# Ordering the products of a split-precision projection by the half they read

### Which function is being tuned?

```python
h = _layernorm(x, axis=-1) * (1 + ca) + sa
x = x + ga * _L0_attn_ref(h, Wq, bq, Wk, bk, Wv, bv, Wg, bg, Wo, bo)
h = _layernorm(x, axis=-1) * (1 + cb) + sb
x = x + gb * _L0_ffn_ref(h, W_up, W_gate, W_down)

# in _L0_attn_ref
q = heads(x @ Wq.T + bq)
k = heads(x @ Wk.T + bk)
v = heads(x @ Wv.T + bv)
g = jax.nn.sigmoid(heads(x @ Wg.T + bg))
q = jax.nn.elu(apply_rope(q)) + 1.0
k = jax.nn.elu(apply_rope(k)) + 1.0
# then a running state S += k v, Z += k over chunks of 64 tokens; out = g * (q S) / (q Z)
```

### What was edited?

A projection took, for each tile of tokens and each chunk of the inner dimension, its three products one after the other, and then the bias, with waits for the low weights and low rows ahead of all of it. It now takes four products of the high rows with the high weights, four of the high rows with the low weights, two of the bias, and four of the low rows with the high weights. It waits for the high rows (and high weights) first, for the low weights ahead of the second part, for the bias ahead of the third and for the low rows ahead of the last. The number of products and their operands are the same.

```diff
@@ -1068,43 +1068,45 @@
                 turn_free(("n", k))
                 turn(by_chunk(turn_bank["n", k]), n1[:, tiles(ORDER[k])], TILES * k + 1).then_inc(n1_turned, 1)
 
-            def project(g, cols, dst, sig):
-
-                for s in range(TILES):
-                    toks = slice(s * P, (s + 1) * P)
-                    for c in range(DC):
-                        nc.tensor.matmul(dst[:, s], n1_hi[:, g, c, toks], wa_hi[:, c, cols], start=s == 0 and c == 0, stop=False,
-                                         skip_group_check=True)
-                        nc.tensor.matmul(dst[:, s], n1_hi[:, g, c, toks], wa_lo[:, c, cols], start=False, stop=False,
-                                         skip_group_check=True)
-                        nc.tensor.matmul(dst[:, s], n1_lo[:, g, c, toks], wa_hi[:, c, cols], start=False, stop=False,
-                                         skip_group_check=True)
+            def project(g, cols, dst, sig, low_made):
+
+                def products(n, w, start=False, stop=False):
+
+                    for s in range(TILES):
+                        for c in range(DC):
+                            last = nc.tensor.matmul(dst[:, s], n[:, g, c, s * P:(s + 1) * P], w[:, c, cols], start=start and s == 0 and c == 0,
+                                                    stop=stop and c == DC - 1, skip_group_check=True)
+                    return last
+
+                pe.wait_ge(n1_hi_made, POS[g] + 1)
+                products(n1_hi, wa_hi, start=True)
+                pe.wait_ge(*low_made)
+                products(n1_hi, wa_lo)
                 pe.wait_ge(bias_lo, 1)
                 for s in range(TILES):
-                    last = nc.tensor.matmul(dst[:, s], pick[:], bias_a[:, cols], start=False, stop=True, skip_group_check=True)
-                last.then_inc(sig, 1)
+                    nc.tensor.matmul(dst[:, s], pick[:], bias_a[:, cols], start=False, stop=False, skip_group_check=True)
+                pe.wait_ge(*rows_split(POS[g]))
+                products(n1_lo, wa_hi, stop=True).then_inc(sig, 1)
 
             def project_unit(g, kind):
 
                 u = UNIT[g, kind]
-                pe.wait_ge(*rows_split(POS[g]))
                 if u == 0:
-                    pe.wait_ge(wk_lo_made, 1)
+                    pe.wait_ge(wk_hi_made, 1)
                     pe.wait_ge(picks_made, 2)
                 if kind == "q":
-                    pe.wait_ge(wvqg_lo_made, DC)
+                    pe.wait_ge(wvqg_hi_made, DC)
                 if u >= 2:
                     pe.wait_ge(rope_multiplied, u - 1)
-                project(g, K if kind == "k" else Q, by_tile(unit_bank[u % 2]), projected)
+                project(g, K if kind == "k" else Q, by_tile(unit_bank[u % 2]), projected, (wk_lo_made, 1) if kind == "k" else (wvqg_lo_made, DC))
 
             def project_half(kind, g):
 
                 n = HALF[kind, g]
-                pe.wait_ge(wvqg_lo_made, DC)
-                pe.wait_ge(*rows_split(POS[g]))
+                pe.wait_ge(wvqg_hi_made, DC)
                 if n:
                     pe.wait_ge(half_read, n)
-                project(g, V if kind == "v" else G, by_tile(VALUE), half_projected)
+                project(g, V if kind == "v" else G, by_tile(VALUE), half_projected, (wvqg_lo_made, DC))
 
             def sum_prefix(g):
```

### Where does the old version spend its time?

One profiled execution on the slowest core, in us unless ns is written; L12 is line 12 of the kernel. 1 busy time (PEld: TensorE's weight loads), 2 busy tenths in 40 slices (PEclk: granted clock), 3 DMA queues, 4 the chain that ended last, 5 costly groups with the idle time before them and its releaser, 6 DMA issues.

```text
span 97.5 us, 2273 instructions; the slowest of 8 cores (96.3 to 97.5 us)
## 1 busy us (share of the span) xinstructions
PE 80.6 (83%) x866; PEld 68.6 (70%) x866; DVE 74.2 (76%) x170; ACT 62.6 (64%) x111; POOL 56.3 (58%) x68
## 2 busy tenths in 40 slices
PE   0000599999999999999999996991899999999970
PEld 0000397898886789999878884880678988888850
DVE  0449888999999098999828999999977769554551
ACT  5044599929999999999989159040642866766000
POOL 7145525659699745769975890687003400999310
PEclk9999999999999999999999999999759999999998
DMA  2799999999999000000000000000000000000032
GB/s 29 184 202 272 315 293 364 341 274 334 353 353 310 29 7 0 0 0 0 7 0 0 3 7 0 0 7 0 0 0 0 10 0 0 0 0 7 0 123 92
DMA packets 3711, 9.54 MB, mean 98 GB/s; under 512 B 370, under 2 KB 1522, under 8 KB 3188
## 3 DMA queue, kind: packets, MB, share of 16 engines
q1 hardware_dynamic: 3700, 9.40, 31.2%
HBM read 8.87 MB, written 0.52 MB: 96 GB/s over the span
## 4 chain that ended last, share of the span: by engine, by line
PE 70%; DVE 14%; DMA 4%; POOL 4%; issue 3%; ACT 1%; SPq 1%; DVEq 0%; POOLq 0%
PE bank L1076 9%; PE bank L1078 8%; PE bank L1080 8%; PE bank L1240 7%; PE bank L1241 7%; PE bank L1046 5%; DMA x_sb<-in_x 4%; PE bank L1084 4%; PE bank L1258 4%; PE bank L1207 4%; PE bank L1260 4%; DVE w L791 3%; PE bank L1008 3%; PE bank L1120 2%; POOL rstd L326 2%
## 5 line engine op out<-in xcount | busy, mean ns | idle before, releaser
L1076 PE MATMUL bank<-wa_hi,n_hi 128*128 128x256 f16 x80 | 22.2, 278 | 0.0
L1078 PE MATMUL bank<-wa_lo,n_hi 128*128 128x256 f16 x80 | 22.2, 277 | 0.0
L1080 PE MATMUL bank<-wa_hi,n_lo 128*128 128x256 f16 x80 | 22.1, 276 | 0.0
L1046 PE MATMUL bank<-small,n 128*128 128x128 f32 x32 | 6.2, 334 | 10.8 <-ACT n L526 10.8
L336 POOL TENSOR_TENSOR turned<-turned 128x512 f32<-128x512 f32 x10 | 14.6, 1473 | 0.7 <-DVE turned L681 0.7
L1240 PE MATMUL bank<-n_hi,w 128*128 128x256 f16 x64 | 14.1, 273 | 0.0
L1241 PE MATMUL bank<-n_lo,w 128*128 128x256 f16 x64 | 14.1, 272 | 0.0
L342 POOL TENSOR_TENSOR n_lo<-o,n_hi 128x512 f16<-128x512 f32 x7 | 9.6, 1378 | 7.4 <-DVE n_hi L666 7.4
L1046 PEld LDWEIGHTS bank<-small,n 128*128 128x128 f32 x32 | 4.3, 168 | 12.1 <-issue 10.3
L681 DVE TENSOR_TENSOR turned<-bank,rope 128x1024 f32<-128x1024 f32 x10 | 12.1, 1220 | 0.5
L377 POOL TENSOR_TENSOR wa<-n 128x512 f16<-128x512 f32 x7 | 8.7, 1266 | 6.5 <-ACT n L557 6.5
(11 more groups left out here) (123 smaller groups left out, 196.6 us busy)
## 6 DMA issues: line engine op xcount, KB each, us to landing
x_sb<-in_x SPq DMA_DIRECT2D x8, 256.0 KB, 7.0
wf<-in_w_up SPq DMA_DIRECT2D x1, 1024.0 KB, 11.6
wmod<-in_w_mod_b SPq DMA_DIRECT2D x1, 1024.0 KB, 14.7
wf<-in_w_gate SPq DMA_DIRECT2D x1, 1024.0 KB, 17.2
wf<-in_w_down SPq DMA_DIRECT2D x1, 1024.0 KB, 18.9
wa<-in_w_vqg SPq DMA_DIRECT2D x1, 768.0 KB, 9.2
wmod_t<-in_w_mod_a SPq DMA_DIRECT2D x1, 512.0 KB, 6.5
wa<-in_w_k SPq DMA_DIRECT2D x1, 256.0 KB, 7.7
```

What stands on the lines that cost most here:

```text
L1046: last = nc.tensor.transpose(dst[:, c], src[:, c * P:(c + 1) * P], ident)
L1076: nc.tensor.matmul(dst[:, s], n1_hi[:, g, c, toks], wa_hi[:, c, cols], start=s == 0 and c == 0, stop=False, skip_group_check=True)
L1078: nc.tensor.matmul(dst[:, s], n1_hi[:, g, c, toks], wa_lo[:, c, cols], start=False, stop=False, skip_group_check=True)
L1080: nc.tensor.matmul(dst[:, s], n1_lo[:, g, c, toks], wa_hi[:, c, cols], start=False, stop=False, skip_group_check=True)
```

### How long did it take before?

| what | value |
| --- | --- |
| median of 3 runs | 99.9 us (99.55 to 100.36) |
| the profiled execution's own time | 99.29 us |
| its span on the slowest core (core 7) | 97.5 us |
| spans of the 8 cores | 96.3 to 97.5 us |
| granted TensorE clock by core | 0.977 to 1.000 |
| busy: TensorE / VectorE / ScalarE / GpSimd | 83% / 76% / 64% / 58% |
| products at L1076, L1078, L1080 | 80 each, mean 278, 277, 276 ns |

### What happened to the run time?

Run time went down by 1.1%.

The change made the kernel faster by 1.1%: 98.30 and 99.28 us, against a median of 99.80 us (99.55 to 100.36, five runs) for the kernel before on the same chip. The ratio is 0.989, with a 95% interval of 0.984 to 0.994. It rests on two of the five runs: in the other three, two cores took 107 to 109 us at a granted clock of 0.84 to 0.85, and those are left out.

What follows compares the result with a forecast made beforehand. TensorE was taken to bound the kernel from 16.45 to about 54.8 us. Gains of 0.18 and 0.09 us summed to 0.27, of which 0.25 of 99.9 us should arrive: 99.65 us, range 99.0 to 100.3.

Steps and rivals of the forecast that it cites:

- TensorE bounds the stretch: From 16.45 to about 54.8 us the kernel is bound by TensorE, which carries 70% of the chain of waits.
- the 14 products keep their pace: In each projection, weight loads follow the added waits without a gap, 0.11 us apart, as behind the bias products' wait.
- the gain reaches the end: VectorE, taking the chain over at 54.85 us, stood partly idle from 48 to 52 us, so 0.25 us should arrive.
- the second projection's wait is worth 0.09 us: GpSimd's low rows were ready at 18.68 us; the second projection began at 18.73, the first let go at 18.64: 0.09 us.
- full pace comes at the same moment: At the first projection, TensorE's half pace ends at an unchanged moment, so starting 0.35 us sooner is worth 0.18 us.
- the 0.27 of the sum: Gain at the first two projections together: 0.18 + 0.09 = 0.27 us.
- the first projection's wait for the low weights is worth 0.18 us: Four products of the first projection can start some 0.35 us sooner, at half pace worth 0.18 us.
- The feared cost of the waits within a projection: Two more waits in each of 20 projections, 0.03 us each, cost 1.2 us: 100.8 us; slower by over 1%: 0.09.

### Why was the prediction wrong?

The main cause: TensorE bounds the stretch from the first projection to 54.8 us, and three projections at its head stood with all their 14 products behind a low half that only some of them need. The one that cost most is the second's wait for the low rows that GpSimd makes of group 1. With the changed order and waits (the new form) in the second projection alone, VectorE's last rotation (the end of that stretch) came 41.62 us after the first filler product that TensorE runs ahead of the projections, against 42.15 before and 41.21 with the whole change, each the mean of eight cores. With the new order of products but the old waits it came at 42.11, and the kernel took 0.997 of the time before (interval 0.993 to 1.001). By the ratio the kernel gained 1.1 us of 99.8 (interval 0.6 to 1.6). The profile of the change saves 0.94 us of the stretch, and a second one, on another chip, 0.68. Part of the difference is luck: the clock rose 3.3 us after the first filler on the mean of the cores that record it in the first profile, and 4.0 us in the second and in the kernel before.

**That TensorE bounds the stretch, that the 14 products keep their pace, and that the gain reaches the end: right.** From the third projection to the last rotation it took 34.65 us before and 34.64 after, and from there to the end 42.05 and 42.03, each the mean of eight cores.

**That the second projection's wait is worth 0.09 us: wrong, and this is the step that failed.** It was read on core 7, the slowest, as the distance from 18.64 to 18.73 us. There TensorE ran at half pace until 18.0 us, and the slow products filled the time until the low rows came. On five of the other seven cores the same wait put 0.71 to 0.94 us between two starts that are else 0.11 us apart. A short gap on one core was taken for a cheap wait, when the wait set the start of the second projection on seven of the eight (on core 2 the low rows came 0.6 us before it). Before, the third projection started 7.39 to 7.59 us after the first filler, however early or late the clock rose. With the new form in the second projection alone it started at 6.88 us at the earliest, and that kernel's one run took 98.88 us.

**The condition that full pace comes at the same moment did not hold on that core.** It came 5.4 us after the first filler before, and 3.3 us after it with the change. In both kernels this moment differs from core to core (1.6 to 5.4 us before; 2.1 to 4.7 and 2.5 to 5.4 us in two profiles of the change), so nothing shows that the change sets it. What the change does is let an early clock count. With a rise at 5.4 us the change left 42.07 of 42.15 us, so even there it gained 0.08 us and not the 0.27 of the sum. With a rise at or below 3.35 us it took 41.02 to 41.29 us and so saved 0.9 to 1.1 us.
The Trainium skill ("TensorE: Matmul & The Clock Gate", Part 1, "What's actually happening") says that the same kernel can have a different number of slow products at its start from one run to the next. The traces agree, from core to core as well: with the change, none to six of the first 27 distances between products were those of half pace, 0.21 us, in one profile, and none to nine in the other.

**That the first projection's wait for the low weights is worth 0.18 us by itself: wrong.** With the changed order and waits in the first projection only, it started 0.4 to 0.9 us sooner than the low weights allow, and the second waited that away for its low rows: the third projection started at 7.49 to 7.57 us on seven of eight cores.

**The third wait was not seen.** Behind the first two stood the third projection's wait for the low half of the value weights. With two projections in the new form, the last rotation came no earlier than 41.44 us after the first filler on any core; with three, one core had 41.12, and with all 20 the earliest had 41.02. The third projection was never changed without the first two, so its share by itself is not shown.

**The feared cost of the waits within a projection did not come.** At 0.03 us each, two more waits in 20 projections would have cost 1.2 us. The starts stayed 0.11 us apart across them, and the 16 projections from the third projection to the last rotation took no longer (34.64 us against 34.65).

What stays open is how much of the 1.1 us is the change's own. The interval of 0.6 to 1.6 us covers both profiles, and the stretch behind the last rotation, which took the same with the change on the mean, differs between the cores of one execution by 1.56 us (41.10 to 42.66 before), more than the whole gain.

### What carries over to other kernels?

When a group of accumulating products waits for several operands, sort the products by how late their operand comes and put each wait ahead of the first product that needs it. Here nearly all of the gain came from three groups at the head of a bound stretch, and the others lost nothing. To price such a wait, look at all cores: a core that runs slowly just there hides it. Behind each wait that goes away, look up the next one: the operand of the following group may be the next to be late, and it may leave no mark in the trace before, as the low value weights did here.

### What did the runs show of the hardware?

**Two engines that take turns.** GpSimd's subtraction for the low rows of group 1 has two lengths, and which it has goes by the order of two starts. VectorE's operation on the low value weights (L741, two inputs from SBUF) begins at nearly the same time. In the eight profiles, 64 cores in all, the subtraction began at the same moment or up to 0.09 us later on 54 cores, and took 1.87 to 1.97 us. On the other ten it began at least 0.13 us ahead and took 1.15 or 1.16 us. One of these is core 3 of the kernel before:

```profile
16.29 1.16 POOL L342 TENSOR_TENSOR n_lo<-o,n_hi 128x512 f16<-128x512 f32 x1
16.48 2.65 DVE L741 SCALAR_TENSOR_TENSOR wa_lo<-wa,wa_hi 128x768 f16<-128x768 f32 x2 [0.18 <-ACT wa_hi L448]
```

VectorE pays in the same way, as its operation is two instructions of 0.95 us each when nothing is in their way. Where the first of them starts ahead of GpSimd, it takes 0.94 to 0.96 us, GpSimd takes 0.71 to 0.81 us longer, and the second takes 1.90 to 1.92 us. Where GpSimd starts 0.13 to 0.56 us ahead, GpSimd is not slowed and the first takes 1.42 to 1.84 us. (On the tenth core GpSimd had ended before VectorE began, and neither was slowed.) Core 7 and core 3 of the kernel before:

```profile
17.58 1.91 DVE L741 SCALAR_TENSOR_TENSOR wa_lo<-wa,wa_hi 128x768 f16<-128x768 f32 x1
...
16.48 1.78 DVE L741 SCALAR_TENSOR_TENSOR wa_lo<-wa,wa_hi 128x768 f16<-128x768 f32 x1 [0.18 <-ACT wa_hi L448]
```

So of two that overlap, the one that starts second waits for the first. The Trainium skill ("GPSIMD Engine Reference", 1. Specifications) says that GpSimd shares its interfaces to SBUF with VectorE and that the two contend when a VectorE instruction has two inputs there. The lengths agree with that; no run took the VectorE operation away. The cost of 0.72 us lies right on the wait that the change shortens.

**A later fall of the clock outweighs the change.** Behind the last rotation the cores of one execution part into two kinds. In the kernel before, three cores took 41.10 to 41.37 us from there to the end, and their record has no fall of the clock in that time. The other five took 42.45 to 42.66 us, and their record has the clock falling to half 13 to 14 us behind the rotation. Core 7 is one of them:

```profile
64.00:68.00 4.00, 2.26 (x74) 1.69 (x71) 3.90 (x13) 0.60 (x1) 3.40 (x4) 1.00 0.02 4
68.00:72.00 4.00, 3.44 (x12) 2.65 (x13) 3.56 (x8) 2.82 (x5) 0.00 (x0) 0.66 0.00 0
```

TensorE was busy for 2.26 of the 4.00 us in the first row, at a granted clock of 1.00, and in the second row the granted clock was 0.66 on the mean. The change has the same two kinds, again three cores and five (41.13 to 41.30 and 42.38 to 42.65 us). So some 1.3 us lie between the two kinds. No run here took this fall away.

**A clock that the view does not show.** The view of busy time by stretch gives a granted clock of 1.00 from the start of the span, while the products of core 7 before were 0.21 us apart until 18.0 us. Ahead of the clock's first rise, the pace of the starts is the surer reading.
